# First layernorm ahead of clearing and weight preparation, and the first half's maxima copied first in slot 4

### What does this kernel compute?

```python
x = x + attn(layernorm(x))          # 16 heads, causal, rotary
x = x + ffn(layernorm(x))           # soft routing to 64 experts x 32 slots
# attn, per batch
kv_c = rms(x @ W_kv) * g_kv;  q_c = x @ W_q
q = concat[q_c @ W_qdec, rope(q_c @ W_qrope)]
k = concat[kv_c @ W_kdec, rope(x @ W_krope)]
out = softmax(causal(q k^T * scale)) @ (kv_c @ W_vdec) @ W_o
```

### What does the change do?

The clearing of the stacks is written as 32-bit values (`pairs`), one half of it by GpSimd at the start of step -2, the other by VectorE at the end of step -3 and in slot 1 of step -2. VectorE starts with step -3 itself; `prepare` moves from the end of step -3 to slot 1 of step -2 on both engines. The loads are put in another order, and eight small ones are issued by ScalarE. The two subtractions that make `wll` stand at the end of every step of VectorE. In ScalarE's slot 4 the copy of the first half's maxima and its DMA stand ahead of the exponential. `LATE` is empty, so the second scores stay where they were.

```diff
@@ -190,8 +190,15 @@
 
         latents_cast, latents_ready = sem("latents_cast"), sem("latents_ready")
         first_loaded, loaded, x_first = sem("first_loaded"), sem("weights_loaded"), sem("x_first")
-        x_rest = sem("x_rest")
+        x_rest, few_loaded = sem("x_rest"), sem("few_loaded")
         zeroed, filled, cast = sem("zeroed"), sem("stacks_filled"), sem("weights_cast")
+        filled_late = sem("late_stacks_filled")
+
+
+        MINUS_ONES = -0.007857322692871094
+
+        def pairs(stack):
+            return stack[96:128, :, :].rearrange("p h t -> p (h t)").bitcast(F32)
         c_set, weights_ready = sem("chain_setup"), sem("weights_ready")
         c_ln1, mom1, rstd1_ready, nb1_ready = (sem("chain_ln1"), sem("moments1"), sem("rstd1"),
                                                sem("nb1"))
@@ -222,7 +229,7 @@
         xT2_ps, xT2h_ready, xT2l_ready = sem("xT2_ps"), sem("xT2h_ready"), sem("xT2l_ready")
         phi_in, phi_ps, shift_in = sem("phi_in"), sem("phi_ps"), sem("shift_in")
         high_ready, low_ready = sem("high_ready"), sem("low_ready")
-        LOADS = 17
+        LOADS = 9
         STACKED = 16 * 12
         FIRST, LAST = -3, BATCH + 1
 
@@ -236,6 +243,9 @@
 
         def weighed(s):
             return (-1, s + 2) if s < 6 else (0, s - 6)
+
+
+        LATE = ()
 
 
         def unit_heads(u):
@@ -260,17 +270,13 @@
                 for dst, src in ((ident[:, :], c_ident), (wqkv[:, :], w_qkv)):
                     sp.dma_start(dst, src).then_inc(first_loaded, 16)
                 sp.dma_start(x2[:, 0:4, :], x_v[:, 0:4, :]).then_inc(x_first, 16)
-                for dst, src in ((raw[:, 0:1024], w_k), (rope[:, :, :], c_rope),
-                                 (maskf[:, :], c_mask)):
+                sp.dma_start(raw[:, 0:1024], w_k).then_inc(loaded, 16)
+                for i in range(2):
+                    sp.dma_start(raw[64 * i:64 * i + 64, 1024:], w_q).then_inc(loaded, 16)
+                for dst, src in ((rope[:, :, :], c_rope), (maskf[:, :], c_mask)):
                     sp.dma_start(dst, src).then_inc(loaded, 16)
                 for i in range(2):
-                    sp.dma_start(raw[64 * i:64 * i + 64, 1024:], w_q).then_inc(loaded, 16)
-                for i in range(2):
                     sp.dma_start(craw[64 * i:64 * i + 64, 0, :], w_qc).then_inc(loaded, 16)
-                for i in range(4):
-                    sp.dma_start(craw[32 * i:32 * i + 32, 1:3, :], w_kcv).then_inc(loaded, 16)
-                for i in range(4):
-                    sp.dma_start(gain[32 * i:32 * i + 32, :], g_kv).then_inc(loaded, 16)
 
                 for half in range(2):
                     sp.dma_start(wo[64 * half:64 * half + 64, :],
@@ -332,7 +338,8 @@
                                          ).then_inc(content_out, 16)
                         send_lo(k + 1, nxt, 0, 1)
                         if k == -1:
-                            sp.wait_ge(filled, 4)
+                            sp.wait_ge(filled, 2)
+                            sp.wait_ge(filled_late, 2)
                         wait(sp, st_done, 8 * (k - 1) + 4)
                         fetch(k + 1, nxt, 0)
                         send_hi(k + 1, nxt, 1, 0)
@@ -401,6 +408,9 @@
                     if k == -2:
                         pool.wait_ge(cast, 3)
                         pool.memset(differ[0:1, 0:127], -1.0).then_inc(zeroed, 1)
+                        pool.memset(pairs(ks[1]), MINUS_ONES).then_inc(filled_late, 1)
+                        pool.memset(pairs(qs[1]), 0.0).then_inc(filled_late, 1)
+                        pool.wait_ge(filled_late, 2)
                     for s in range(8):
                         if s == 3 and has[-2]:
                             inverse_root(rstd2, var2, var2_ready, rstd2_ready, k - 1)
@@ -434,9 +444,13 @@
 
             @block.scalar
             def _(act):
+                for i in range(4):
+                    act.dma_start(craw[32 * i:32 * i + 32, 1:3, :], w_kcv).then_inc(few_loaded, 16)
                 act.wait_ge(first_loaded, 32)
                 act.activation(wlh[:, 0:QR], wqkv[:, 0:QR], ACT.Copy)
                 act.activation(wlh[:, QR:], wqkv[:, :], ACT.Copy).then_inc(latents_cast, 1)
+                for i in range(4):
+                    act.dma_start(gain[32 * i:32 * i + 32, :], g_kv).then_inc(few_loaded, 16)
 
                 def prepare():
                     act.activation(ident16[:, :], ident[:, :], ACT.Copy).then_inc(cast, 1)
@@ -491,6 +505,8 @@
                         ins.then_inc(done, 1)
 
                     for s in range(8):
+                        if s == 4 and has[0]:
+                            maxima_out(k, par, 0)
                         if s == 0 and has[1]:
                             wait(act, proj_done, 9 * (k + 1) + CONTENT + 1)
                             wait(act, content_lo, k + 1)
@@ -518,6 +534,8 @@
                             if has[1]:
                                 wait(act, proj_done, 9 * (k + 1) + 7)
                             act.activation(xTh[:, :], pre[:, 0:T], ACT.Copy).then_inc(xTh_ready, 1)
+                        if k == -2 and s == 1:
+                            prepare()
                         if s == 3 and has[1]:
                             rotary_hi(k + 1, 0, 1)
                         if s == 3 and has[2]:
@@ -530,8 +548,6 @@
                                 ins = act.activation(sq[:, i], lat[:, KVR * i:KVR * i + KVR],
                                                      ACT.Square, accum_out=ssum[:, i:i + 1])
                             ins.then_inc(ssum_ready, 1)
-                        if s == 4 and has[0]:
-                            maxima_out(k, par, 0)
                         if s == 4 and has[-2]:
                             normalise(lambda i: xn2[:, 2 * (k - 2) + i, 0:D], k - 2, rstd2, nb2,
                                       nb2_ready, xn2_ready)
@@ -575,24 +591,14 @@
                         if s == 7 and has[3]:
                             wait(act, xT_ps, k + 3)
                             normalise(lambda i: xn[:, i, :], k + 3, rstd, nb, nb1_ready, xn_ready)
-                    if k == -3:
-                        prepare()
                 steps(step)
 
             @block.vector
             def _(dve):
-                for i in range(2):
-                    dve.memset(ks[i][96:128, :, :], -1.0).then_inc(filled, 1)
-                    dve.memset(qs[i][96:128, :, :], 0.0).then_inc(filled, 1)
-                dve.wait_ge(latents_cast, 1)
-                dve.tensor_tensor(wll[:, 0:QR], wqkv[:, 0:QR], wlh[:, 0:QR].bitcast(F32),
-                                  ALU.subtract)
-                dve.tensor_tensor(wll[:, QR:], wqkv[:, :], wlh[:, QR:].bitcast(F32),
-                                  ALU.subtract).then_inc(latents_ready, 1)
-
                 def prepare():
                     setup = Chain(dve, c_set)
                     dve.wait_ge(loaded, 16 * LOADS)
+                    dve.wait_ge(few_loaded, 16 * 8)
 
                     for part, order in ((0, "p e d g c"), (1, "p c e g d")):
                         src = craw[:, 1 + part, :].rearrange("p (g e c d) -> " + order, g=GROUPS,
@@ -690,6 +696,9 @@
                             wait(dve, xTh_ready, k + 3)
                             dve.tensor_tensor(xTl[:, :], pre[:, 0:T], xTh[:, :].bitcast(F32),
                                               ALU.subtract).then_inc(xTl_ready, 1)
+                        if k == -2 and s == 1:
+                            dve.memset(pairs(qs[0]), 0.0).then_inc(filled, 1)
+                            prepare()
                         if s == 2 and has[-2]:
                             wait(dve, y_ps, k - 1)
                             at = slice(2 * (k - 2), 2 * (k - 1))
@@ -734,7 +743,12 @@
                             dve.tensor_tensor(low[:, at], proj[:, :], high[:, at].bitcast(F32),
                                               ALU.subtract).then_inc(low_ready, 1)
                     if k == -3:
-                        prepare()
+                        dve.memset(pairs(ks[0]), MINUS_ONES).then_inc(filled, 1)
+                    dve.wait_ge(latents_cast, 1)
+                    dve.tensor_tensor(wll[:, 0:QR], wqkv[:, 0:QR], wlh[:, 0:QR].bitcast(F32),
+                                      ALU.subtract)
+                    dve.tensor_tensor(wll[:, QR:], wqkv[:, :], wlh[:, QR:].bitcast(F32),
+                                      ALU.subtract).then_inc(latents_ready, 1)
                 steps(step)
 
             @block.tensor
@@ -850,7 +864,8 @@
                             turn_maxima(k, 0)
                         if s == 0 and has[1]:
                             project(k + 1, 1 - par, CONTENT)
-                        keys_by_queries(s)
+                        if s not in LATE:
+                            keys_by_queries(s)
                         if s == 1 and has[2]:
                             wait(pe, xn_ready, k + 3)
```

(2 more changed lines are left out.)

### What did one profiled run look like?

The page is one execution under the profiler, slowest core; times in us unless marked ns, Lnnn a source line. Parts: engine busy times, 40 slices in busy tenths (PEclk is TensorE's granted clock), DMA queues, the critical chain, the costliest instruction groups (busy, mean ns, idle before and its releaser), DMA issues. The chain is left out here.

```text
span 991.7 us, 18757 instructions
## 1 busy us (share of the span) xinstructions
PE 869.1 (88%) x6400; PEld 620.3 (63%) x6400; DVE 757.8 (76%) x1127; ACT 428.5 (43%) x878; POOL 412.2 (42%) x407
## 2 busy tenths in 40 slices
PE   0788789888888988875799999999889999999996
PEld 0666677777777777553466665666557656666652
DVE  6376788787787887444799999999828778777774
ACT  2335566666666665452233333343425323333320
POOL 1466777777777777430355554545500000000000
PEclk9999999999999999996999999999979999999998
DMA  5245444444454444403411111111000000000000
GB/s 155 74 135 175 137 135 138 142 139 137 146 147 138 141 138 138 134 18 123 143 51 52 56 56 48 50 53 53 22 1 1 1 11 11 12 6 6 11 11 21
DMA packets 76677, 78.43 MB, mean 79 GB/s; under 512 B 9785, under 2 KB 65497, under 8 KB 76409
## 3 DMA queue, kind: packets, MB, share of 16 engines
q1 hardware_dynamic: 76090, 77.31, 26.7%
q10 hardware_dynamic: 512, 0.13, 0.1%
HBM read 41.62 MB, written 23.07 MB: 65 GB/s over the span
## 5 line engine op out<-in xcount | busy, mean ns | idle before, releaser
L1058 POOL TENSOR_TENSOR e<-e,rden_d 128x1024 f32<-128x1024 f32 x64 | 122.6, 1916 | 134.8 <-DVE rden_d L1142 134.8
L464 ACT ACTIVATE pt<-score 128x768 f32<-128x768 f32 x128 | 103.5, 809 | 107.6 <-PE score L781 105.6
L630 DVE TENSOR_REDUCE mx<-score 128x6 f16<-128x768 f32 x128 | 122.8, 959 | 25.1 <-PE score L797 24.6
L1363 ACT ACTIVATE ec<-lg_c 128x512 f32<-128x512 f32 x128 | 76.6, 598 | 132.0 <-PE lg_c L1429 132.0
L647 DVE TENSOR_TENSOR prod<-proj,rope 128x512 f32<-128x512 f32 x128 | 88.0, 687 | 58.4 <-PE proj L766 56.5
L1244 PE MATMUL xacc<-e,xd 128*128 128x512 f32 x256 | 120.6, 593 | 1.1 <-DVE raw L1175 0.8
L1456 PE MATMUL yps<-ec,yt 128*128 128x512 f32 x256 | 116.4, 600 | 5.8 <-DVE ec L1387 5.8
L381 POOL TENSOR_SCALAR_AFFINE_SELECT pt<-pt 128x512 f32<-128x512 f32 x128 | 81.3, 636 | 72.6 <-ACT pt L464 72.6
L1082 ACT ACTIVATE e<-lg 128x1024 f32<-128x1024 f32 x64 | 65.5, 1023 | 105.3 <-PE lg L1228 105.3
L793 PE MATMUL score<-mask,identb 128*128 128x256 bf16 x256 | 72.1, 282 | 22.0 <-DVE mx L630 21.0
L1151 DVE TENSOR_REDUCE md<-lg 128x32 f32<-128x1024 f32 x64 | 78.3, 1224 | 16.4 <-PE lg L1218 15.3
(11 more groups left out here) (171 smaller groups left out, 1915.0 us busy)
## 6 DMA issues: line engine op xcount, KB each, us to landing
ks<-rope_d SPq DMA_DIRECT2D x96, 128.0 KB
qs<-rope_d SPq DMA_DIRECT2D x96, 128.0 KB
rope_d<-rh SPq DMA_DIRECT2D x64, 128.0 KB
rope_d<-rl SPq DMA_DIRECT2D x64, 128.0 KB
xth<-xT2h SPq DMA_DIRECT2D x64, 64.0 KB, 1.8
xtl<-xT2l SPq DMA_DIRECT2D x64, 64.0 KB, 1.9
xd<-xn SPq DMA_DIRECT2D x64, 64.0 KB, 1.8
ks<-content_d SPq DMA_DIRECT2D x96, 32.0 KB
```

The costliest lines, as they stand in the source:

```text
L464: act.activation(pt[:, (u // 2) % 2, at:at + 2, :], score[:, 0:2, 0:384], ACT.Exp, scale=SCALE).then_inc(exp_done, 1)
L630: dve.tensor_reduce(mx[:, half, :, at:at + 3:2].rearrange("p b e -> p e b"), score[:, 2:4, 0:384].rearrange("p e (b t) -> p e b t", b=3), ...
L1058: pool.tensor_tensor(w, w, rden[:, r % 2, :].unsqueeze(2) .broadcast_to([128, HALF_E, SLOTS]), ALU.mult).then_inc(scaled, 1)
```

### How long did it take before?

| what | value |
|---|---|
| time, median of 3 runs | 998.81 us (996.85 to 999.33) |
| the profiled execution: time, span | 993.4 us, 991.7 us |
| busy share: TensorE (PE), VectorE (DVE), ScalarE (ACT), GpSimd (POOL) | 88%, 76%, 43%, 42% |
| 100 to 220 us (steady attention): PE, DVE, ACT, POOL busy | 103.06, 93.93, 73.43, 86.70 us of 120 |
| first load of x (256 KB): issued, time to landing | at 1.74 us, 2.8 us |
| DMA traffic, first burst (weights) | over by about 9.5 us |
| ACT `prepare`, between its first and last instruction | 16.94 to about 20.3 us |
| exponential of one unit (L464), mean of one | 809 ns |
| copy of the maxima (L480) / issue of its DMA (L483) | 0.36 us / 0.63 us |
| one step of attention, from `mx` of slot 0 (199.15) to the next (222.79) | 23.64 us |

### What was predicted before the run?

The prediction took VectorE, clearing the stacks, to bound the start, with nothing overlapping it. From 998.8 us it took 9.0 for the start and 1.5 for slot 4, added 0.5 for the wll pair: 988.8 us, range 984 to 993.5 us.

### Faster or slower?

New time over old: 0.9902, so faster.

| | before | after |
|---|---|---|
| median of 4 runs | 997.83 us (992.99 to 999.33) | 985.84 us (984.38 to 988.25) |
| ratio, 95% interval | | 0.9902 (0.9876 to 0.9929) |
| span of the profiled execution | 991.7 us | 984.1 us |
| first projection starts | 25.37 us | 17.81 us |
| first and last maxima of attention | 55.7, 433.2 us | 48.1, 423.7 us |

The ratios leave out the few executions that were slow as a whole, and they needn't equal the quotients of the medians (0.988 here).

What follows compares the result with a forecast made beforehand.

Steps and rivals of the forecast that it cites:

- The start: Kernel start: VectorE's clearing delays statistics and first projection; with the change the projection starts some 9 us earlier.
- rival of a start held by the loads: Kernel start: the early loads hold it, so that only 5 us come from it; no chance of its own.
- the failed step: Slots 4 and 6: maxima's copy and DMA 0.81 us earlier, TensorE's 0.93 us wait mostly gone; 1 to 2 us gained.
- The repeated pair: End of VectorE's steps: wll subtractions in 21 steps, 8 us of work before a 1.42 us wait, cost 0.5 us.
- The strongest other side: Whole kernel: pair unabsorbed (+8 us), later exponential (+3 us), start gains only 5 us; about 1004 us, slower at 0.04.
- late exponential: ScalarE's slot 4: exponential 0.9 us later has slack; on the other side it costs 0.2 us a step, +3 us.

Runs made afterwards that it cites:

- run 21: Not a run label: the words "now run 21 times" say that the whole change makes the two wll subtractions in all 21 steps; whole change 985.84 us.

### Why the prediction held, and what in it was off

**The main cause.** The gain comes from the start. With all of the change but the slot-4 order (the maxima's copy ahead of the exponential) the kernel took 0.9918 of the time before (0.9896 to 0.9941), 8.2 us less; the whole change took 0.9902 (0.9876 to 0.9929), and the first projection started at 17.81 us in place of 25.37 us. Before it, nothing but this chain ran, and the first maxima of attention came 7.6 us earlier too (48.1 in place of 55.7 us), so nearly all of the 7.56 us reaches the end. Somewhat over half of it is the clearing in 32-bit form: that alone moved the first projection to 21.21 us and the time to 0.9969 (0.9939 to 0.9999). The rest is the order, with the layernorm ahead, `prepare` and the loads in new places and half of the clearing on GpSimd. In the run with the 32-bit form alone VectorE still waited 1.49 us for the weights' loads and 0.83 us for ScalarE's split of the weights, and with the whole change it waited for neither; how the rest divides further wasn't run.

**The sum.** It was -9.0 us for the start, -1.5 us for slot 4, +0.5 us for the `wll` pair: 988.8 us, a ratio of 0.990, against a measured 985.84 us and 0.9902. The forecast held, but its terms were not all sized rightly, and one of its steps missed.

**The start: mechanism right, size too large by 1.4 us.** It was said that VectorE's clearing binds the start, that x lands at about 4.7 us, that the loads are over by 9.5 us, that ScalarE's part of the preparation ends near 12.5 us and that the weights are ready near 16 us. x was there at 4.91 us. The weights were ready at 17.71 us. One part of this is that VectorE's preparation took 5.5 us (12.21 to 17.71 us) and not 4.5 us. Of that, 0.8 us is the scaling of the content weights: its four instructions took 1.56 to 1.58 us beside GpSimd's second clearing, in all five traces with this start, and 0.77 to 0.78 us in the three traces where GpSimd cleared nothing; the fourth started 0.03 us after GpSimd's clearing ended. That GpSimd's clearing fits before its own next work was right, but it wasn't free for VectorE. The other part is a gap of 0.48 us ahead of each of VectorE's two 32-bit clearings.

The loads were misread. What was over by 9.5 us was their large burst; the last weights were issued at 10.11 us in the kernel before. With the change they landed at 12.11 us, and ScalarE's part ended at 14.91 us and not at 12.5 us. That this cost nothing is luck: VectorE was later still, by 0.1 us. The prediction's rival of a start held by the loads fell by that margin only. With the rest of x held behind the weights these landed at 11.35 us, and the first projection stayed at 17.86 us.

**Slot 4: the failed step.** It was said that the copy comes one exponential earlier and so does its DMA, and that TensorE's wait of 0.93 us in slot 6 for the second scores mostly goes. The issue did come a microsecond nearer to the maxima (1.55 us behind them in place of 2.53 us). The landing hardly followed: from maxima to second scores the median was 7.65 us before, 7.63 us with the order alone and 7.35 us with the whole change. The waits in slot 6 fell from 17.1 us in all to 13.5 us with the order alone and 9.9 us with the whole change, and those for the other half's DMA in slot 2 grew from 10.7 us to 16.0 and 13.2 us. The DMA's 4 KB share the DMA engines with twelve loads of the next batch's stacks, issued around the same time. With those loads held until the maxima had landed, SyncE could go on 3.6 us after the issue and the wait in slot 6 was gone, but the kernel took 1.5% more than the kernel before. The Trainium skill, DMA: Bandwidth & Descriptors, section Queues, rings and completion order, says that the queues of SyncE and ScalarE are rings on the same 16 engines and that a DMA's semaphore increment lands only after every earlier write of that engine, across its queues. The run with the loads held agrees: the same DMA landed within 3.6 us (median) in place of letting TensorE go on after 5 to 6 us. Of the two, the shared engines are the larger part: the DMA's own last packet was done 4.2 us after the issue before, 5.1 us with the order alone, 2.9 us with the loads held and 1.4 us where no loads followed, and the last count of its semaphore came 0.9, 0.8, 0.5 and 0.4 us behind it.

The size of the term, 1 to 2 us, was hedged on another ground, that VectorE is busy through slots 5 to 7. The order alone measured 0.9986 (0.9954 to 1.0017), 1.4 us less at the middle, and from 4.6 us less to 1.7 us more at the ends: neither shown nor refuted. If the 1.5 us are right, they are so by luck, as the wait that was to pay for them didn't go.

**The repeated pair: right.** It was said that the two subtractions that make `wll`, now run 21 times, fall before a wait of 1.42 us for the projection and cost next to nothing. The median of that wait over the steps went from 1.49 to 0.90 us. With the pair run once VectorE had 7.2 us less to do and waited 7.2 us more for projections (57.0 in place of 49.8 us), and the kernel, at 0.9919 (0.9886 to 0.9951) of the time before, was no faster than the whole change. Half a microsecond more or less can't be seen in these runs.

**The strongest other side** needed the pair paid in full, a costly late exponential and a load-bound start. The first and the last were each tested and fell, the last narrowly. The late exponential was tested only together with the earlier copy, where the two came to 1.4 us less.

### What carries over to other kernels?

At the start of a kernel, before the pipeline fills, nearly every microsecond of the one engine that others wait for counts: put there only what the first result needs, halve the elements of a fill by writing wider words, and give the rest to an idle engine. Then look whether the helper slows the first engine (here GpSimd's clearing cost VectorE 0.8 us), and at which engine or load comes second: here it was 0.1 us behind. To bring the issue of a small DMA forward is not to bring its landing forward: look at what the other queues send in that stretch first, and read the time from issue to the consumer before and after. Extra instructions on a busy engine cost nothing where a wait longer than they are follows, and the idle time in brackets tells that.

### What did the runs show of the hardware that was not expected?

A fill is paid by the element and not by the byte: 4,096 f16 elements on each of 32 partitions took VectorE 3.47 us, 2,048 f32 elements over the same bytes 1.76 us, and GpSimd 1.80 us. The Trainium skill, VectorE: DVE Perf Modes, section Zero memsets can be issued as uint32 (trn2), states one cycle per element whatever the type; the trace agrees, and it shows the same for a value other than zero, written as a 32-bit float whose halves are both the wanted f16 number.

GpSimd's clearing can stop VectorE. With GpSimd's clearing of `qs` from 11.71 to 13.51 us, VectorE's first three scalings of 128x64 f32, started at 12.21 to 12.59 us, all ended at about 13.6 us, and the fourth started at 13.55 us; the four took 1.57 us and not 0.78 us. VectorE's own clearing beside GpSimd's first one took 1.76 us, as it does alone.

While the pipeline fills, the same matmul runs at two speeds in different executions, and the clock column doesn't show it. At the same 44.53 us, in the kernel before and in that with the slot-4 order alone, whose starts are alike up to 40 us:

```profile
44.53 0.41 PE L766 MATMUL proj<-lq,low 128*128 128x256 f32 x1
```

```profile
44.53 0.28 PE L766 MATMUL proj<-xTl,high 128*128 128x256 f32 x1
```

From the view of windows, two stretches of the kernel before and two of that with the slot-4 order alone (stretch, length, busy time and count of PE, PEld, DVE, ACT, POOL, granted clock, DMA share, GB/s):

```profile
44.00:50.00 6.00, 4.43 (x18) 3.84 (x19) 1.98 (x4) 1.99 (x8) 2.99 (x4) 1.00 0.39 107
66.90:70.20 3.30, 3.02 (x19) 2.75 (x20) 2.13 (x4) 1.25 (x3) 2.13 (x3) 0.50 0.49 158
```

```profile
44.00:50.00 6.00, 3.38 (x22) 2.74 (x23) 4.29 (x12) 1.53 (x4) 4.63 (x6) 1.00 0.39 106
50.00:56.00 6.00, 4.42 (x28) 3.84 (x27) 2.33 (x4) 3.04 (x8) 3.43 (x4) 0.54 0.42 137
```

The granted clock reads 1.00 (2.4 GHz) in both from 44 to 50 us, yet the matmul takes 0.41 or 0.28 us. The 1.00 of the kernel before is no reading: the record of the clock in its trace begins only at 56.6 us, that of the other trace at 40.2 us, and a stretch ahead of the record is shown as 1.00. The durations tell the level. In all eight traces this matmul took about 0.41 us ahead of the first entry and 0.28 us behind it, and 0.41 us again where 0.50 (1.2 GHz) is on record, as from 66.9 to 70.2 us. So up to the first entry TensorE ran at the lower of its two levels. The first entry lies anywhere from 36.3 to 56.6 us in these traces. With the slot-4 order alone, where it came at 40.2 us, the first maxima came at 51.4 us and not at 55.7 us, though nothing of the start was changed; with the 32-bit clearing alone, where it came at 36.3 us, they came at 47.3 us. So two single traces can differ by 4 us at that point whatever the edit, and the time of the first projection, which stands ahead of this, is the safer mark.
